# Feed-forward pass of a four-part layer: router as one 32-bit product, first masks of the next batch turned earlier, low parts of the batch moved ahead of the last maxima

### What is the reference?

```python
def _L0_ffn_ref(x, c1_w, c2_w, w1, w2t):     # x is the layer norm of the running x
    inter = xf @ c1_w.T @ c2_w.T             # router, rank 16: 512 -> 16 -> 1792
    blk = inter.reshape(B * T, 1792 // 32, 32)
    idx = jnp.argmax(blk, axis=-1) + jnp.arange(0, 1792, 32)   # one of each 32
    w1_g = w1[idx]
    w2_g = w2t[idx]
    h = jax.nn.relu(jnp.einsum('bkm,bm->bk', w1_g, xf))
    out = jnp.einsum('bk,bkm->bm', h, w2_g)
    return out.reshape(B, T, M)
...
x = x + _L0_attn_a_ref(_layernorm(x), ...)
x = x + _L0_ffn_ref(_layernorm(x), ...)
x = x + _L0_attn_b_ref(_layernorm(x), ...)
x = x + _L0_ffn_ref(_layernorm(x), ...)
```

### What does the change do?

The router is one product in plain 32-bit (`c1s` times `zf`), with no split of c1, and is issued at the end of chunk 5. The variance of the next batch is taken at the end of chunk 3 and its normalisation at the end of chunk 4 (before: 4 and 5). The scores and maxima of the next batch's chunk 0 are issued in chunk 6, and its masks are turned ahead of the last `down` product. The low parts of the next batch are written ahead of the second of those maxima. The sums over x on GpSimd move behind the first chunk, and all squares stand in chunk 2. At the start of a pass c2 is rounded in two pieces, and the tile `z` of the first pass is shared with the attention ahead of it.

```diff
--- before.py
+++ after.py
...
-        with ExitStack() as early:
-            c1_raw = sb_in(nc, early)(f"{tag}c1_raw", [P, DT, CROWS])
-        c1l, c1h = (sb(f"{tag}c1_{x}", [P, DT, CROWS], F32R) for x in ("low", "high"))
+        c1s = sb(f"{tag}c1", [P, DT, CROWS])
         c2s = sb(f"{tag}c2_stacked", [CROWS, INTER], F32R)
-        zh, zl = z
-        zf = sb(f"{tag}z", [P, DT, S])
+        zh, zl, zf = z if given else [*z[:2], sb(f"{tag}z", [P, DT, S])]
...
-        order = [("I", 0), ("I", 1)]
+        order = []
         for c in range(NCH):
-            order += [("M", c)] + ([("I", 2 * c + 2), ("I", 2 * c + 3)] if c + 1 < NCH else [])
-            order += [("mean", 0)] * (c == 1) + [("var", 0)] * (c == 4)
-        order += [("T", 0)]
-        BEFORE = ["T"] if given else ["mean", "var", "T"]
+            order += [("M", c)] * (c > 0)
+            order += [("I", 2 * c + 2), ("I", 2 * c + 3)] if c + 1 < NCH else [("next I", 0), ("next I", 1), ("next M", 0)]
+            order += [("mean", 0)] * (c == 1) + [("var", 0)] * (c == 3) + [("T", 0)] * (c == 5)
+        BEFORE = [("mean", 0), ("var", 0)] * (not given) + [("T", 0), ("next I", 0), ("next I", 1), ("next M", 0)]
...
-            def router_first(it):
-                e.wait_ge(zh_ready, of_ln(it, DT) + DT)
-                e.wait_ge(zl_ready, of_ln(it, DT) + DT)
+            def router(it):
                 bank, full = aux_write(e, it, "T")
-                for n, (w, z) in enumerate([(c1h, zh), (c1h, zl), (c1l, zh)]):
-                    for d in range(DT):
-                        mm = e.matmul(bank[0:CROWS, :], w[:, d, :], z[:, d, :],
-                                      start=n == 0 and d == 0, stop=n == 2 and d == DT - 1)
+                if it is None:
+                    e.wait_ge(c1_in, 16)
+                for d in range(DT):
+                    if it is None and not given:
+                        e.wait_ge(first_z, d + 1)
+                    elif d == 0:
+                        e.wait_ge(z_ready, of_ln(it, 1) + 1)
+                    mm = e.matmul(bank[0:CROWS, :], c1s[:, d, :], zf[:, d, :], start=d == 0, stop=d == DT - 1)
                 mm.then_inc(full, 1)
 
-            def first_router():
-                bank, full = aux_write(e, None, "T")
-                e.wait_ge(c_low, 1)
-                for d in range(DT):
-                    e.wait_ge(zh_ready, d + 1)
-                    e.matmul(bank[0:CROWS, :], c1h[:, d, :], zh[:, d, :], start=d == 0, stop=False)
-                    e.matmul(bank[0:CROWS, :], c1l[:, d, :], zh[:, d, :], start=False, stop=False)
-                    e.wait_ge(zl_ready, d + 1)
-                    mm = e.matmul(bank[0:CROWS, :], c1h[:, d, :], zl[:, d, :], start=False, stop=d == DT - 1)
-                mm.then_inc(full, 1)
-
-            def router_scores(it, c, halves=(0, 1)):
-                if c == 0:
-                    aux_done(e, it - 1 if not first_batch(it) else None, "T")
-                    if first_batch(it):
-                        e.wait_ge(c_low, 2)
-                for half in halves:
-                    bank, full = aux_write(e, it, "I", 2 * c + half)
-                    for k in range(2):
-                        t = 2 * half + k
-                        mm = e.matmul(bank[:, k * CH:(k + 1) * CH], ts[:, t * P:(t + 1) * P],
-                                      c2s[:, c * CH:(c + 1) * CH], start=True, stop=True)
-                    mm.then_inc(full, 1)
+            def scores_of(bank, c, half):
+                for k in range(2):
+                    t = 2 * half + k
+                    mm = e.matmul(bank[:, k * CH:(k + 1) * CH], ts[:, t * P:(t + 1) * P],
+                                  c2s[:, c * CH:(c + 1) * CH], start=True, stop=True)
+                return mm
+
+            def router_scores(it, c, half):
+                if first_batch(it) and c == 1:
+                    e.wait_ge(c_low, 2)
+                bank, full = aux_write(e, it, "I", 2 * c + half)
+                scores_of(bank, c, half).then_inc(full, 1)
+
+            def next_scores(it, half):
+                if half == 0:
+                    aux_done(e, it, "T")
+                    if it is None:
+                        e.wait_ge(c_low, 1)
+                bank, full = aux_write(e, it, "next I", half)
+                scores_of(bank, 0, half).then_inc(full, 1)
 
             def turn_masks(it, c):
-                e.wait_ge(mask_ready, it * 2 * NCH + 2 * c + 2)
-                bank, full = aux_write(e, it, "M", c)
+                if c:
+                    e.wait_ge(mask_ready, it * 2 * NCH + 2 * c + 2)
+                    bank, full = aux_write(e, it, "M", c)
+                else:
+                    e.wait_ge(mask_ready, 2 if it is None else (it + 1) * 2 * NCH + 2)
...
             def up(it, j):
                 e.wait_ge(h_masked, it * IT + j + 1)
+                if j == 0:
+                    e.wait_ge(zh_ready, of_ln(it - 1, DT) + DT if not first_batch(it) else DT)
+                    e.wait_ge(zl_ready, of_ln(it - 1, DT) + DT if not first_batch(it) else DT)
...
             def body(it, first, last):
-                router_scores(it, 0)
+                if ahead or not last:
+                    normalised = {1: mean, 3: var}
+                else:
+                    normalised = {}
                 for c in range(NCH):
                     up(it, 2 * c)
                     if c == 0:
-                        up(it, 1)
+                        if first:
+                            up(it, 1)
+                            turn_masks(None, 0)
+                            router_scores(it, 1, 0)
+                        else:
+                            router_scores(it, 1, 0)
+                            up(it, 1)
+                        router_scores(it, 1, 1)
                     else:
-                        if c == 1:
-                            router_scores(it, 1, [1])
                         down(it, 2 * c - 2)
-                    turn_masks(it, c)
-
-                    if c + 1 < NCH:
-                        router_scores(it, c + 1, [0])
+                        turn_masks(it, c)
+                    if c and c + 1 < NCH:
+                        router_scores(it, c + 1, 0)
+                    elif c and not last:
+                        next_scores(it, 0)
                     if c:
                         up(it, 2 * c + 1)
                         if c + 1 < NCH:
-                            router_scores(it, c + 1, [1])
+                            router_scores(it, c + 1, 1)
+                        elif not last:
+                            next_scores(it, 1)
                         down(it, 2 * c - 1)
-                    if c == 1 and (ahead or not last):
-                        mean(it)
-                    if c == 4 and (ahead or not last):
-                        var(it)
+                    if c in normalised:
+                        normalised[c](it)
+                    if c == 5 and not last:
+                        router(it)
                 down(it, IT - 2)
                 if not last:
-                    router_first(it)
+                    turn_masks(it, 0)
                 down(it, IT - 1)
...
-            first_router()
+            router(None)
+            for half in range(2):
+                next_scores(None, half)
...
             def body(it, first, last):
-                chain = Chain(e, dve_step, it * (3 * 2 * NCH + 3) + 3)
-                find_max(it, 0, 0, chain)
-                find_max(it, 0, 1, chain)
+                chain = Chain(e, dve_step, it * (3 * 2 * NCH + 3) + 9)
+                normal = ahead or not last
                 if not first:
                     add_out(it - 1)
                 for c in range(NCH):
-                    if c == 2 and (ahead or not last):
+                    if c == 2 and normal:
                         centre(it)
-                    if c == 5 and (ahead or not last):
+                    if c == 4 and normal:
                         variance(it)
+                    if c + 1 == NCH and not last:
+                        stack_t(it)
                     for half in range(2):
                         keep_hidden(it, 2 * c + half)
+                        if c + 1 == NCH and half == 1 and normal:
+                            low_z(it)
                         if c + 1 < NCH:
                             find_max(it, c + 1, half, chain)
-                    if c == 5 and (ahead or not last):
+                        elif not last:
+                            find_max(it, 0, half, chain, "next I")
+                    if c == 4 and normal:
                         normalise(it, chain)
-                if ahead or not last:
-                    low_z(it)
-                if not last:
-                    stack_t(it)
 
             e.sem_inc(h_masked, 2)
             if rank is not None:
                 first_normalise(Chain(e, dve_step))
                 low_z(None)
```

(102 more changed lines are left out.)

### What did one profiled run look like?

The page is one execution under the profiler, slowest core; times in us unless marked ns, Lnnn a source line. Parts: engine busy times, 40 slices in busy tenths (PEclk is TensorE's granted clock), DMA queues, the critical chain, the costliest instruction groups (busy, mean ns, idle before and its releaser), DMA issues. The chain is left out here.

```text
span 2881.4 us, 41531 instructions
## 1 busy us (share of the span) xinstructions
PE 2615.5 (91%) x14476; PEld 2048.0 (71%) x14476; DVE 1775.2 (62%) x3488; ACT 1311.4 (46%) x2952; POOL 1006.8 (35%) x742
## 2 busy tenths in 40 slices
PE   4788988778988979999999997999999999789899
PEld 2444443456766768888888875888888887567677
DVE  3564655167777656666666646666666664777775
ACT  2354545332211256666665645666666664322221
POOL 2111122154222244444444423444444442452221
PEclk7889998889999999999999999999999999899999
DMA  4334142130000011110001100111001100300000
GB/s 157 100 93 131 48 112 60 37 115 1 1 0 0 11 51 37 37 36 29 30 14 36 37 30 8 38 37 36 29 7 36 36 22 1 115 1 15 15 15 15
DMA packets 114422, 117.42 MB, mean 41 GB/s; under 512 B 7204, under 2 KB 86948, under 8 KB 114276
## 3 DMA queue, kind: packets, MB, share of 16 engines
q1 hardware_dynamic: 113968, 115.77, 13.3%
q10 hardware_dynamic: 340, 0.14, 0.0%
HBM read 92.09 MB, written 22.68 MB: 40 GB/s over the span
## 5 line engine op out<-in xcount | busy, mean ns | idle before, releaser
L1956 POOL TENSOR_TENSOR rope_straight<-rope_straight,rope_crossed 128x512 f32<-128x512 f32 x160 | 207.3, 1296 | 498.9 <-DVE rope_crossed L1736 498.9
L558 POOL TENSOR_TENSOR f_hidden_low<-f_hidden,f_hidden_high 128x512 fp32r<-128x512 f32 x112 | 145.2, 1296 | 523.7 <-ACT f_hidden_high L496 523.7
L1754 DVE TENSOR_TENSOR o_low<-o_sum,o_high 128x512 fp32r<-128x512 f32 x128 | 88.5, 692 | 318.6 <-ACT o_high L1940 318.6
L983 DVE TENSOR_REDUCE a_max<-a_work 128x1 f32<-128x384 f32 (+3 forms) x352 | 204.9, 634 | 109.9 <-PE a_work L871 107.0
L1098 ACT ACTIVATE a_probs<-a_scores 128x512 f32<-128x512 f32 x320 | 173.9, 597 | 160.4 <-PE a_scores L893 84.5
L1843 ACT ACTIVATE probs<-probs,exp_bias 128x256 f32<-128x256 f32 (+1 forms) x512 | 240.2, 470 | 5.6 <-DVE exp_bias L1719 5.5
L1848 ACT ACTIVATE probs<-probs,exp_sum_inverse 128x256 f32<-128x256 f32 (+1 forms) x512 | 205.2, 472 | 32.4 <-DVE exp_sum_inverse L1724 32.4
L1854 ACT CAST q_high<-rope_straight 128x512 fp32r<-128x512 f32 x128 | 79.5, 621 | 292.3 <-POOL rope_straight L1956 292.3
L1564 PE MATMUL w_sum<-o_high,wo_high 128*128 128x512 f32 x512 | 203.5, 397 | 7.5 <-DVE xt L1761 4.7
L1564 PE MATMUL w_sum<-o_high,wo_low 128*128 128x512 f32 x512 | 202.7, 396 | 0.0
L272 PE MATMUL f_hidden_sum<-z_high,f_w_high 128*128 128x512 f32 x448 | 189.2, 422 | 14.0 <-DVE f_hidden L396 14.0
(11 more groups left out here) (258 smaller groups left out, 7636.9 us busy)
## 6 DMA issues: line engine op xcount, KB each, us to landing
a_queries<-a_q_stacked SPq DMA_DIRECT2D x16, 1024.0 KB, 6.3
wq_raw<-in_L_attn_b_wq SPq DMA_DIRECT2D x32, 512.0 KB, 3.7
wo_raw<-in_L_attn_b_wo SPq DMA_DIRECT2D x16, 1024.0 KB, 6.5
a_q_stacked<-a_q_part_high SPq DMA_DIRECT2D x32, 256.0 KB
f_w_raw<-in_L_ffn_w SPq DMA_DIRECT2D x14, 512.0 KB, 10.4
f_w_raw<-in_L_ffn_w2t SPq DMA_DIRECT2D x14, 512.0 KB, 11.2
a_q_stacked<-a_q_part_low SPq DMA_DIRECT2D x16, 256.0 KB
wkv_raw<-in_L_attn_b_wk SPq DMA_DIRECT2D x16, 256.0 KB, 6.5
```

Of the source, the lines that this page charges most:

```text
L558: e.tensor_tensor(hl[:, j % 2], hm[:, :], f32(hh[:, j % 2]), ALU.subtract).then_inc(hl_ready, 1)
L983: e.tensor_reduce(mx[:, t % 2, to:to + nh], bank, AX.X, ALU.max).then_inc(work_free[k], 1)
L1956: e.tensor_tensor(ra[:, slot], ra[:, slot], rb[:, slot], ALU.add).then_inc(roped, 1)
```

### What were the times without the change?

| | before |
|---|---|
| median of 3 runs | 2882.4 us (2881.21 to 2889.54) |
| the profiled execution, its own time | 2883.13 us |
| its span | 2881.4 us |
| granted TensorE clock, mean | 0.948 |
| TensorE busy (PE) | 2615.5 us, 91% |
| VectorE busy (DVE) | 1775.2 us, 62% |
| ScalarE busy (ACT) | 1311.4 us, 46% |
| GpSimd busy (POOL) | 1006.8 us, 35% |

### What was predicted before the run?

TensorE was taken to set the pace except at hand-overs between batches: 13.2 - 0.9 - 4.5 = 7.8 us saved at each of six, 47 us, plus 1 us at pass starts; 2882.4 - 48 gives 2834 us, range 2820 to 2852.

### Faster or slower?

New time over old: 0.9936, so faster.

The changed kernel took 2864.2 us (2862.2 to 2865.8, 5 runs), the kernel before 2881.2 us (2880.6 to 2889.5, 5 runs). The ratio is 0.9936, with a 95% interval of 0.9924 to 0.9947: 17 to 18 us saved where 48 were forecast, and outside the range of 2820 to 2852 us.

The account below looks back on a forecast made before the run.

Parts of the forecast that it names:

- The loss before: At each hand-over between batches, TensorE idles 9.9 us, the slow-clock router loses 2 us and slow products 1.3 us: 13.2 us.
- what remains after the change: Per hand-over, TensorE still waits about 3 us ahead of the turned masks and loses 1.5 us to a lowered clock.
- Six equal hand-overs: Each of six changes from one batch to the next saves 7.8 us, 47 us in all.
- The starts of the passes: At the passes' starts, losing the split of c1 but gaining slower products saves 1 us.
- The router's price: Four 32-bit router products take about 3.7 us, 0.9 us more than twelve fast ones, at each hand-over.
- The way to a slower kernel: z_low stays 6.4 us, TensorE idles 8 us, lowered clock costs 6 us: 14.9 us per hand-over, 2892 us; slower: chance 0.03.

### Why was the prediction wrong: the way was right, the remainder after the change was mis-sized?

The main cause of the measured outcome: TensorE waited for VectorE at each hand-over of one batch to the next, and the change replaced one such wait by another. Before, TensorE stood 5.4 us ahead of the router for the low part of z (`z_low`) and then ran at half clock. After, TensorE stands 5.0 us for the next batch's masks, since VectorE writes the low part of z (3.2 us, and 1.2 us of waiting for the high part) ahead of the last maxima; the last `down` block then runs in part or wholly at the lower clock, 3.9 to 5.3 us instead of 2.9. With the low part moved behind those maxima and nothing else changed, the wait was 1.1 us, the clock stayed full, and the kernel took 2824.4 us instead of 2864.2.

Point by point:

- **The loss before, forecast at 13.2 us per hand-over, held.** The second batch of the first pass took 102.6 us before. With the low part behind the maxima it took 92.2 us, of which 2.1 us are waits that remain (1.2 and 0.9) and 0.6 us the wider router (3.4 against 12 x 0.233 = 2.8 us); a batch with no loss would take 89.5 us by the old router, 13.1 us less than it did. This is worked out by difference from the faster kernel, not read off one trace.
- **The term that failed is what remains after the change.** The prediction put it at 4.5 us: 3 us of waiting and 1.5 us of lowered clock. In that same batch it was 8.7 us (98.85 us less 90.1, a batch with no loss and the wider router): 5.1 us of waiting, 2.7 us of lower clock (2.4 in the `down` block, just under 0.4 in the turning of the masks), and 0.9 us at the next batch's second masks, which stood there before too (1.0 us) and which the forecast let go. The wait was sized too small because the forecast set z_low and one set of maxima (about 7 us) against two `down` blocks (5.6 us), and started both at the same time. These terms give 1.4 us; the rest of the forecast's 3 us has no stated source. VectorE does not start there: it has the other half of the maxima, 3.7 us, ahead of the last masked hidden tile. That tile came 2.6 us after its sum was complete (686.7 and 689.4 us) and took 0.7 us, and 1.2 us for z_high followed, which is also in the trace of the kernel before. From the complete sum to the masks VectorE needed 11.0 us, while TensorE had 6.0 us of work.
- **"Six equal hand-overs" failed too.** The last hand-over of the second pass gained 0.0 us. No sums over x run there, so z_low took 3.2 us already before and the router waited only 1.9 us for it: the forecast took the first pass's rows for all six. The first hand-over of each pass gained 1.7 and -0.3 us instead of 3.8. In the first batch GpSimd also splits weights: ScalarE stood 4.85 us in a square for a sum behind two splits and copied the masks late. With squares and sums ahead of the splits the first batches took 2.3 and 0.8 us less; on top of the moved low part, 1.2 us each. Most of the rest of that loss lies where the normalisation now runs beside splits: the step to the eleventh masked tile is 12.5 us in the first batch and 8.7 in the next, and one step of the normalisation in it took 2.87 us instead of 0.69. A further 1.5 to 1.9 us lies at the step to the fourth masked tile, which is 6.3 and 5.8 us in the first batches and 4.4 with the sums over x put back in their old place. The part of the normalisation was read from the trace and not tried alone.

```profile
665.54 2.87 DVE L369 SCALAR_TENSOR_TENSOR f_ln_tmp<-f_ln_tmp 128x512 f32<-128x512 f32 x1
```

- **The sum with these terms:** an ordinary hand-over would give 13.1 - 0.6 - 8.7 = 3.8 us; 3.8, 4.9 and 3.8 us were measured at the three that are ordinary (the lower clock behind the mask wait was shortest at the one with 4.9, 3.9 us for the `down` block against 5.3), 1.7 and -0.3 us at those of the first batches, and 0.0 us at the last of the second pass. So 13.9 us came where 47 were forecast: of the 33 us missing, 22 are the ordinary gain of 4.2 in place of 7.8 us at six places, 7 the two first batches and 4 the last hand-over. With 1.0 us in the two last batches that is 14.9 us within the passes. The starts of the passes gave 1.9 us each, where 1 us in all was forecast; that part was not tried alone.
- **The router's price was nearly right.** With the router issued twice the kernel took 22 us more, of which 3.4 us at each of six places by the steps of the timeline, so one router costs 0.6 us more than twelve fast products; 0.9 was forecast. The Trainium skill, page "FP8 and Floating Point Precision", section "TensorE Precision Notes", says that true 32-bit products take four passes through the array; 3.4 us for four products of 512 columns, against 0.233 us for one pass, agrees with nearly four passes each.
- **Taking the router off z_low is what brought the gain; the reordering gave part of it back.** With the router alone changed and all else in its old order the kernel took 2845.4 us, 19 us less than with the whole change. More than two thirds of what the reordering cost within the passes (11.8 of 17.3 us) lies in the two first batches, where GpSimd and ScalarE also split weights.
- **Moving the sums over x paid.** Put back, they made z_low's four subtractions 6.4 us instead of 3.2 and the kernel 12 us slower than the changed one. The Trainium skill, page "SBUF — State Buffer", section "SBUF: two separate sides", says that VectorE, when an instruction reads two SBUF inputs, and GpSimd lock a shared port pair for a whole instruction; the subtractions read two SBUF inputs, and with the sums put back the last three of them took 1.75 us each, in step with GpSimd's additions of 1.5 to 1.7 us, instead of 0.68 us; that agrees.
- **The way to a slower kernel** was a wait of 8 us with z_low at 6.4 us. With the sums put back just that wait came (8.3 us), and the kernel was still 6 us faster than before, not 10 slower: the 6 us of lower clock assumed behind it were too many. At the first hand-over the clock stood at 0.50 for the last `down` block and at 0.99 from the next batch's first `up` block on, and at the five hand-overs that have these sums that block took 3.9 to 5.0 us instead of 2.9.

### What carries over to other kernels?

When a wait is taken out of a chain, write down the whole queue of the engine that stands behind it, from the last thing that is on time to the thing awaited, and not only the items that are moved: here the other half of the maxima and a wait for ScalarE made a forecast of 3 us into 5. Whatever is needed latest goes last in that queue; the low part, needed one block later than the masks, cost 40 us by standing ahead of them. Count the places one by one: first, last and middle rounds of a loop had gains from -0.3 to 4.9 us.

### What did the runs show of the hardware?

The lower clock adds to the wait that it follows, and by an amount that varies: six waits of 5.0 to 5.1 us were followed by 1.4 to 2.8 us lost at half clock (granted clock 0.50). Single waits of 1.1 to 1.2 us left the clock at 1.00, but two waits of 0.95 and 1.89 us within 3 us of each other, in the kernel before, were followed by 0.52 (714 to 717 us). Two engines' elementwise work is not free: the same four subtractions on VectorE took 2.5 us beside an idle GpSimd, 3.2 us when GpSimd's own subtraction ran beside the first of them, and 6.4 us beside GpSimd's sums; one step of the layer norm took 2.87 us beside GpSimd's weight splits and 0.69 us without.
